# Holding the second x tile and the gates back until half of the first x tile has landed

### What does this kernel compute?

```python
x = x + tanh(g_xattn) * xattn(layernorm(x), ctx, Wq, Wk, Wv, Wskip)
x = x + tanh(g_ffn) * ffn(layernorm(x), A, B, Wr)

def xattn(up, down, Wq, Wk, Wv, Wskip):
    q, k, v = Wq @ up, Wk @ down, Wv @ down          # per batch
    attention = softmax(q.T @ k / sqrt(C))
    return Wskip @ up + (attention @ v.T).T

def ffn(x, A, B, Wr):                                # 64 experts of rank 16
    G = softmax over the top 16 of x @ Wr.T, zero elsewhere
    return 2.0 * sum over k, r of (x @ A[k, r]) * G[:, k] * B[k, :, r]
```

### What does the change do?

On SyncE the second half of tile 1 and vs are now issued after a wait for the first half of tile 0. On ScalarE the first half of tile 1 is issued after the same wait, and the first Exp, with its table load, now stands ahead of that wait.

```diff
 # SyncE
             sp.dma_start(qk[:], qk_d).then_inc(qk_in, 16)
             sp.dma_start(x[0][:, N // 2:N], x_d[0, :, N // 2:N]).then_inc(x0_in[1], 16)
+
+            sp.wait_ge(x0_in[0], 16)
             sp.dma_start(x[1][:, N // 2:N], x_d[1, :, N // 2:N]).then_inc(x1_in[1], 16)
             sp.dma_start(vs[:], vs_d).then_inc(vs_in, 16)
 # ScalarE
             act.dma_start(x[0][:, 0:N // 2], x_d[0, :, 0:N // 2]).then_inc(x0_in[0], 16)
             act.dma_start(ctx[:], ctx_d).then_inc(ctx_in, 16)
+            nc.scalar.activation(table_warm[:], nc.const_aps.tensor(0.0, (P, 1), F32), ACT.Exp)
+            act.wait_ge(x0_in[0], 16)
             act.dma_start(x[1][:, 0:N // 2], x_d[1, :, 0:N // 2]).then_inc(x1_in[0], 16)
-            nc.scalar.activation(table_warm[:], nc.const_aps.tensor(0.0, (P, 1), F32), ACT.Exp)
```

### Where does the old version spend its time?

How to read it: one execution, slowest core, us unless ns; L and a number is a source line. 1 busy time by engine, 2 the same in 40 slices (tenths; PEclk the granted TensorE clock), 3 DMA queues, 4 the chain that set the end, 5 groups by cost and what they waited for, 6 DMA issues and landing times.

```text
span 47.8 us, 1137 instructions; the slowest of 8 cores (47.0 to 47.8 us)
## 1 busy us (share of the span) xinstructions
PE 42.8 (90%) x317; PEld 37.7 (79%) x317; DVE 27.2 (57%) x88; ACT 26.1 (55%) x76; POOL 22.9 (48%) x33
## 2 busy tenths in 40 slices
PE   0997999999969999979999999999999999999800
PEld 1995999898654556759999999999978889999600
DVE  0400839897876786986739997989835006030120
ACT  0092226499999949699997998999050000000000
POOL 2600040136755294090889999999999400000000
PEclk9999999999999999999999999999999999999999
DMA  0079721895889999989710000000000000422003
GB/s 0 4 214 297 155 99 19 254 111 132 235 274 305 343 325 291 339 305 329 315 69 0 14 0 0 0 7 0 0 0 0 0 0 0 150 83 87 23 3 107
DMA packets 3030, 5.84 MB, mean 122 GB/s; under 512 B 336, under 2 KB 1872, under 8 KB 3024
## 3 DMA queue, kind: packets, MB, share of 16 engines
q1 hardware_dynamic: 2592, 5.38, 37.0%
q10 hardware_dynamic: 432, 0.39, 3.6%
HBM read 5.24 MB, written 0.52 MB: 121 GB/s over the span
## 4 chain that ended last, share of the span: by engine, by line
PE 72%; ACT 9%; DMA 7%; issue 3%; DVE 2%; ACTq 0%; DVEq 0%
PE bank L808 8%; PE bank L820 8%; PE bank L813 8%; PE bank L683 8%; PE bank L685 8%; PE bank L684 8%; DMA qk_sb<-qk 7%; ACT prob L355 7%; PE bank L751 5%; PE bank L842 4%; PE bank L736 4%; PE bank L760 2%; PE bank L778 2%; PE bank L851 2%; PE bank L715 2%
## 5 line engine op out<-in xcount | busy, mean ns | idle before, releaser
L683 PE MATMUL bank<-b_hi,hgt_hi 128*128 128x256 f32 (+1 forms) x24 | 7.6, 316 | 0.0
L685 PE MATMUL bank<-b_hi,hgt_lo 128*128 128x256 f32 (+1 forms) x24 | 7.6, 316 | 0.0
L684 PE MATMUL bank<-b_lo,hgt_hi 128*128 128x256 f32 (+1 forms) x24 | 7.6, 316 | 0.0
L296 POOL TENSOR_TENSOR b_lo<-b_raw,b_hi 128x512 fp32r<-128x512 f32 x6 | 7.6, 1288 | 0.0
L842 PE MATMUL bank<-const-bfloat16-1.0 128*128 128x128 bf16 x57 | 5.8, 278 | 1.1 <-PEq L32 1.1
L842 PEld LDWEIGHTS bank<-const-bfloat16-1.0 128*128 128x128 bf16 x57 | 5.3, 129 | 1.2 <-issue 1.1
L355 ACT ACTIVATE prob<-bank,minus_max 128x128 f32<-128x128 f32 x16 | 5.4, 424 | 1.0 <-DVE minus_max L490 1.0
L614 DVE TENSOR_TENSOR result<-bank,signed_x 128x256 f32<-128x256 f32 x4 | 1.6, 422 | 7.6 <-PE bank L685 7.6
L292 POOL TENSOR_TENSOR a_lo<-a_raw,a_hi 128x512 fp32r<-128x512 f32 x4 | 5.0, 1290 | 0.0
L808 PE MATMUL bank<-xft_hi,a_hi 128*128 128x256 f32 x32 | 4.5, 283 | 0.4 <-ACT xft_hi L391 0.4
L683 PEld LDWEIGHTS bank<-b_hi,hgt_hi 128*128 128x128 f32 x24 | 4.5, 188 | 0.4
(11 more groups left out here) (92 smaller groups left out, 84.7 us busy)
## 6 DMA issues: line engine op xcount, KB each, us to landing
b_raw<-b SPq DMA_DIRECT2D x4, 512.0 KB, 11.8
a_raw<-a SPq DMA_DIRECT2D x3, 512.0 KB, 9.4
a_raw<-a SPq DMA_DIRECT2D x2, 256.0 KB, 4.2
out<-result SPq DMA_DIRECT2D x4, 128.0 KB, 1.8
x_sb<-x ACTq DMA_DIRECT2D x2, 128.0 KB, 4.4
x_sb<-x SPq DMA_DIRECT2D x2, 128.0 KB, 4.2
vs_sb<-vs SPq DMA_DIRECT2D x1, 129.0 KB, 5.0
qk_sb<-qk SPq DMA_DIRECT2D x1, 128.0 KB, 3.4
```

The source lines that it names most:

```text
L296: nc.gpsimd.tensor_tensor(b_lo[:, j], b_raw[:, j], b_hi[:, j].bitcast(F32), ALU.subtract).then_inc(b_lo_made, 1)
L683: nc.tensor.matmul(dst, hi_l, hi_r, start=start, stop=False)
L684: nc.tensor.matmul(dst, hi_l, lo_r, start=False, stop=False)
L685: return nc.tensor.matmul(dst, lo_l, hi_r, start=False, stop=stop)
```

### What were the times without the change?

| what | value |
|---|---|
| time, median of 3 runs | 49.58 us (49.34 to 51.2) |
| time of the profiled execution | 49.63 us |
| span of its slowest core | 47.8 us |
| TensorE busy | 42.8 us (90% of the span) |
| VectorE busy | 27.2 us (57%) |
| ScalarE busy | 26.1 us (55%) |
| GpSimd busy | 22.9 us (48%) |
| transfer of qk on the chain that ended last | 7% of the span |

### What did the forecast say?

The prediction took the kernel, where the change acts, to be bound by the arrival of qk, not x; 49.58 - 0.15 us gained from qk, with tile 1 and the large weights about unchanged, gave about 49.4 us, range 48.95 to 49.85.

### Did it help?

The kernel now needs 1.6% more time.

| | kernel before | changed kernel |
|---|---|---|
| first comparison, median of 4 executions each | 50.39 us (49.34 to 51.35) | 50.8 us (50.04 to 50.98) |
| first comparison, ratio | | 1.0164, 95% interval 1.0108 to 1.022 |
| repeated, 19 and 10 executions | 49.45 us | 49.63 us, ratio 1.0032 (1.0003 to 1.0062) |
| repeated again, 23 and 12 executions | 49.59 us | 49.58 us, ratio 1.0024 (0.999 to 1.0058) |

The ratios leave disturbed executions out (of the changed kernel's first four, those of 50.04 and 50.71 us are undisturbed), and the counts of executions further down leave out those in which cores ran at a granted mean clock of 0.91 or less. In the first comparison two of the four executions of the kernel before took 51.2 and 51.35 us, more than the slowest of the changed kernel. The first profile of the changed kernel is of an execution of 50.98 us.

The account below looks back on a forecast made before the run.

Parts of the forecast that it names:

- the sum: Whole kernel: 49.58 - 0.15 = about 49.4 us, the gain from qk carried to the end.
- qk of one core as the only gate: Start of the chain: qk's 3.38 us transfer, through TensorE's dummies, bounds the energies at 7.90 us; tile 0's statistics don't.
- The gain from qk: Start of the chain: qk freed of three of seven early transfers; 0.1 to 0.2 us gained, carried to the end.
- The bound of 0.20 us: TensorE's start: qk landed at 4.44 us, first 28 dummies end at 4.24, so at most 0.20 us comes off.
- Tile 1 as the strongest way to the slower side: VectorE before the first row maxima: tile 1's halves take 3.5 us or more, maxima 0.5 to 1.0 us later, 50.1 to 50.6 us.
- The large weights: Transfers behind tile 1: they start about when they did, as tile 1 lands about when it did, likeliest at 7.2 us.

Follow-up runs that it names:

- a longer form: The changed kernel with both queues also waiting for the second half of tile 0 and for ctx: 50.75 us, ratio 1.0104 (1.0035 to 1.0173).

### Why was the prediction wrong?

It forecast 49.4 us, no change that can be told, with 0.15 us gained, in a range of 48.95 to 49.85; 50.8 us were measured, against 50.39 for the kernel before beside it, and a ratio of 1.0164.

*The main cause.* The 50.8 us comes from executions in which one core of eight is late, three of the four; it is not a steady cost of the change. Over 25 executions of the changed kernel four had a core more than 1.2 us above the median, over 57 of the kernel before nine: 16% of both. Without the first four executions it was 1 of 21. Two repeated comparisons gave medians of 49.63 and 49.58 us, inside the forecast range, and ratios of 1.0032 (1.0003 to 1.0062) and 1.0024 (0.999 to 1.0058). A steady cost is thus at most about 0.6%, likeliest 0.1 to 0.2 us, and only the first of the two repeats sets it apart from nothing. The rest of the first ratio was, as far as these counts tell, the draw of few executions, which is bad luck. The reasoning had its own gap all the same. One of the three executions of the kernel before that were known beforehand took 51.2 us, and neither the sum nor the range had a term for such an execution.

*What a late core is.* In the changed kernel's first profile the slowest core's ctx landed at 6.10 us, because five of the 16 engines finished it up to 1.6 us after the median part. TensorE then stood idle 0.33 us ahead of the context product. The slowest core of the kernel before has in its chain (start, us, what):

```profile
6.19 0.88 PE bank L851 x4
...
8.49 0.44 DVE minus_max L490
```

Against it, the late core's product starts only 0.05 us later (6.24 and 6.19 us), but it takes 0.31 us longer, the 14 dummies behind it 0.67 and the first two energies 0.47. These add up to the 1.50 us by which the first row maxima are late (9.99 and 8.49 us). The granted clock reads 1.00 there, but its equal dummies start 0.106 us apart, and those of the other cores, at the end of the 14 at the latest, about 0.059 us apart: TensorE runs at about half its pace, as at 1.2 and not at 2.4 GHz.

The traces hold nine late cores, in six profiles of kernels that hold transfers back or reorder them. On all nine TensorE first waited for an early transfer, and its 14 dummies then took 1.40 to 1.70 us in the timeline; on every other core they took 0.98 to 1.31. The late transfer was ctx on five of them, qk on two and the first half of tile 0 on two. On five of the nine TensorE had not yet been at the faster pace, and stayed at the slower one through most or all of these dummies: this core behind 0.33 us of idle time, and others behind 0.67 and 0.89 us with ScalarE's hold alone, 0.99 us where both queues also waited for ctx, and 1.24 us where ctx was issued ahead of tile 0. Idle time doesn't always bring it: two other cores of the changed kernel, whose dummies ahead of it were still 0.106 us apart, idled 0.47 and 0.88 us for ctx, then ran the context product in 0.68 us, which is the fast pace, and had spans of 48.3 and 47.9 us instead of 49.1. That the idle time is what put the faster pace off is inferred from these cores; no run changed it alone. No trace of a late core of the kernel before was kept, so that its late cores are of the same kind is not shown.

With ctx moved to the end of its queue and no hold at all, the kernel took 52.5 us. On two of its cores, which had run at the faster pace before, the granted clock itself was seen at 0.50 until after 11 us. The Trainium skill ("TensorE: Matmul & The Clock Gate", section "What's actually happening") has TensorE's clock at 1.2 GHz when it was idle lately and at 2.4 GHz when it was busy. The granted 0.50 on those two cores, which had waited 1.98 and 1.97 us for ctx, agrees with it.

*The step that failed: qk of one core as the only gate, with no term for a late core.* The prediction took the chain of the slowest core, found qk at its head, and gave ctx no term, though ctx feeds TensorE as directly. On the eight cores of the kernel before, ctx landed at 4.75 to 5.51 us, and on one of them TensorE already waited 0.50 us for it. In three profiles of the changed kernel it landed at 5.24 us on the mean of 24 cores, against 4.99 before, and on the four worst of them at 5.84 to 6.30 us. The time is that of the slowest of eight cores, so such a tail counts and the typical core doesn't. Nor had the prediction a term for TensorE's pace, which on the late core cost 1.45 us behind 0.33 us of waiting.

*The gain from qk,* 0.1 to 0.2 us. qk landed at 3.87 us on the mean of the same 24 cores, against 3.98 before. TensorE's first 28 dummies run on to 4.24 us in any case, so on most cores there was nothing to gain. Of the 0.1 to 0.2 us nothing is seen in the times. The bound of 0.20 us, counted to the landing of qk, was too low: TensorE's idle time behind the dummies on that core of the kernel before was 0.33 us.

```profile
4.57 0.77 PE L846 MATMUL bank<-qk_sb 128*128 128x128 f32 x2 [0.33 <-DMA qk_sb<-qk]
```

Taking one core's gain for that of the kernel was the error.

*Tile 1 as the strongest way to the slower side,* by 0.5 to 1.0 us. This is not what made the first comparison slow: on the late core VectorE waited for no part of tile 1. A small delay is seen. In three profiles of the changed kernel tile 1's last half landed at 7.38 us on the mean, against 7.16 before, and VectorE waited for it by 0.13 to 0.67 us on ten of 24 cores, against 0.28 and 0.59 us on two of eight before. This would fit a steady 0.1 to 0.2 us, but no run shows it as its cause: with SyncE's half of the hold alone the ratio was 1.000 (0.997 to 1.003), with ScalarE's alone 1.0026 (0.9994 to 1.0059) over 14 executions, and with the moved Exp but no wait 1.0005 (0.997 to 1.0041).

*The large weights* started about when they did (7.34 us on the slowest core, 7.19 before), as forecast.

*What was not settled.* Why some engines, or on some cores all early transfers, finish 1 to 2 us late. It was not the core's own new issue meeting the drain, as I first held: with tile 1 issued only after ctx was complete, ctx still straggled to 5.53 to 5.88 us on three cores. Nor was it shown whether ScalarE's hold makes late cores more frequent: alone it had them in 7 of 18 executions, in a longer form in 2 of 4, within the full change in 4 of 25.

### What carries over to other kernels?

Where the time is that of the slowest of several cores, look at the landing of every early transfer on every core: a head start for one transfer is worth nothing where TensorE is busy with other work until then. Changing the order of the transfers was no cure here: with ctx last of its queue the kernel took 52.5 us, and with ctx first, behind the same hold, 51.6. A wait put into an engine's queue for the sake of a transfer also holds back all that the engine has to do behind it, here the copy of the folded weights. And with four executions of each kernel a difference of 1.6% can be the draw: count the executions with one late core before explaining the median.

### What was not expected of the hardware?

- One engine of 16 can hold a 128 KB transfer back by 1.7 us: on one core of the changed kernel fifteen parts of ctx had landed by 4.64 us, the last at 6.30 us.
- An idle time of 0.33 us on TensorE, while it was still at the slow pace (its dummies ahead of it were 0.106 us apart), went with a loss of 1.45 us behind it (0.31 + 0.67 + 0.47 us), more than four times its length.
- The granted clock can read 1.00 while TensorE runs at half pace: no lower clock stands in the slow core's rows, yet its dummies took 0.106 us each. The durations of equal dummies tell the pace more surely there.
- Behind idle times of 1.82 to 1.98 us on four cores, whose dummies had been 0.06 us apart before, the granted clock fell to 0.50. With ctx moved to the end of its queue the two such cores had spans of 50.2 and 50.4 us; three others, which had waited for ctx too and kept the faster pace, had 48.3 to 48.6.
